# The entry of layer 1: first queries computed in their stacked rows, first keys stacked during the MLP, query chunks between the scores

**Profiler page.** One profiled execution on the slowest core, in us unless ns is written; L12 is line 12 of the kernel. 1 busy time (PEld: TensorE's weight loads), 2 busy tenths in 40 slices (PEclk: granted clock), 3 DMA queues, 4 the chain that ended last, 5 costly groups with the idle time before them and its releaser, 6 DMA issues. The chain is left out here.

```text
span 561.0 us, 9958 instructions; the slowest of 8 cores (555.7 to 561.0 us)
## 1 busy us (share of the span) xinstructions
PE 515.0 (92%) x3536; PEld 343.8 (61%) x3536; DVE 381.6 (68%) x1011; ACT 303.3 (54%) x410; POOL 275.2 (49%) x154
## 2 busy tenths in 40 slices
PE   3799999978899999999999989989999999999893
PEld 1688788867567676665488977655454545454331
DVE  0654235435687878762689864888898998998655
ACT  1422221114665756664042233159999899899970
POOL 0311113003897989986122012429769659677411
PEclk9799999996999999999999999969999999999997
DMA  7942179610553535720685735942241340400000
GB/s 192 291 154 73 39 170 198 146 62 10 135 123 86 136 91 129 161 93 3 222 271 182 212 97 75 180 105 32 31 59 16 46 52 9 45 2 1 1 1 37
DMA packets 28158, 55.64 MB, mean 99 GB/s; under 512 B 5597, under 2 KB 17694, under 8 KB 26190
## 3 DMA queue, kind: packets, MB, share of 16 engines
q1 hardware_dynamic: 20190, 47.75, 36.3%
q10 hardware_dynamic: 7920, 7.26, 5.0%
HBM read 36.11 MB, written 7.02 MB: 77 GB/s over the span
## 5 line engine op out<-in xcount | busy, mean ns | idle before, releaser
L1616 DVE CUSTOM_DVE_ANT_0 tile_b<-l_psR,maskN 128x400 f32<-128x400 f32 (+1 forms) x256 | 132.7, 570 | 19.4 <-PE l_psR L1715 18.5
L1531 POOL TENSOR_TENSOR l_pt<-l_pt,l_maskT 128x1024 f32<-128x1024 f32 x50 | 118.0, 2397 | 53.1 <-ACT l_pt L1571 53.1
L835 DVE TENSOR_REDUCE l_acc<-l_psR 128x1 f32<-128x424 f32 (+1 forms) x160 | 87.3, 590 | 26.6 <-PE l_psR L943 26.4
L682 POOL TENSOR_TENSOR l_pair_sums<-l_pt 128x1024 f32<-128x1024 f32 x31 | 73.7, 2381 | 37.9 <-ACT l_pt L772 37.5
L772 ACT ACTIVATE l_pt<-l_psB 128x1024 f32<-128x1024 f32 x64 | 65.6, 1026 | 29.4 <-PE l_psO L982 15.0
L1715 PE MATMUL l_psR<-split_w,qst 64*128 64x400 f32 (+1 forms) x256 | 74.7, 422 | 5.3 <-DVE l_acc L1616 2.7
L1586 ACT ACTIVATE l_pt<-l_pt 128x1024 f32<-128x1024 f32 (+1 forms) x73 | 75.6, 1063 | 1.2 <-POOL l_pt L1531 0.3
L1715 PEld LDWEIGHTS l_psR<-split_w,qst 64*128 64x128 f32 x256 | 38.5, 188 | 58.4 <-DVE l_acc L1616 48.1
L673 POOL TENSOR_TENSOR l_tok<-hT,l_tok 128x1024 fp32r<-128x1024 f32 (+1 forms) x9 | 18.3, 2030 | 86.2 <-ACT l_tok L748 86.2
L943 PE MATMUL l_psR<-l_kst,l_qst 128*128 128x424 f32 (+1 forms) x160 | 53.7, 392 | 6.3 <-issue 3.3
L1768 PE MATMUL l_psO<-l_pt,V 128*32 128x512 f32 (+1 forms) x416 | 58.7, 604 | 0.1
(11 more groups left out here) (157 smaller groups left out, 802.5 us busy)
## 6 DMA issues: line engine op xcount, KB each, us to landing
l_kst<-l_later_keys SPq DMA_DIRECT2D x36, 264.1 KB, 4.6
mid_w<-in_w SPq DMA_DIRECT2D x32, 256.0 KB, 3.6
l_later_keys<-tile_c ACTq DMA_DIRECT2D x24, 256.0 KB, 5.1
split_w<-proj SPq DMA_DIRECT2D x48, 100.1 KB, 3.8
l_kst<-proj SPq DMA_DIRECT2D x12, 264.1 KB, 4.7
l_qst<-proj SPq DMA_DIRECT2D x64, 32.0 KB, 2.5
maskN<-in_maskN SPq DMA_DIRECT2D x2, 800.5 KB, 8.6
hT<-in_ctxT SPq DMA_DIRECT2D x2, 800.0 KB, 17.5
```

Of the source, the lines that this page charges most:

```text
L682: pool.tensor_tensor(pair_sums[:, i, :], pt[:, (full - 1) % NPT0, :], pt[:, full % NPT0, :], ALU.add).then_inc(s_pairs, 1)
L835: dve.tensor_reduce(acc[:, h % 2, qt, c:c + 1], psR[:, ring[at] % NR, 0:w], AX.X, ALU.max).then_inc(s_red, 1)
L1531: pool.tensor_tensor(probabilities(n, r), probabilities(n, r), mask_of(t, r), ALU.add).then_inc(s_padd, 1)
L1616: dve.tensor_tensor_reduce(junk[:, n % 2, 0:hi - lo], bank(at)[:, 0:hi - lo], maskN[:, qt % QT, lo:hi], 1.0, -3e38, ALU.add, ALU.max, acc[ ...
```

**Timings so far.**

| | before |
|---|---|
| time, median | 563.1 us |
| time of the profiled execution | 562.79 us |
| span of the profiled execution, slowest core | 561.0 us |
| PE (TensorE) busy | 515.0 us, 92% |
| DVE (VectorE) busy | 381.6 us, 68% |
| ACT (ScalarE) busy | 303.3 us, 54% |
| POOL (GpSimd) busy | 275.2 us, 49% |

**Reference program.**

```python
q = hidden_state @ Wq + bq            # (b, 512, 512): 4 chunks of 128 columns
k = encoder_hidden_state @ Wk + bk    # (b, 1601, 128): 8 key heads of 16
v = encoder_hidden_state @ Wv + bv
...
scores = jnp.einsum('bkgld,bksd->bkgls', q, k) * scale
scores = scores + encoder_attention_mask[:, :, None, :, :]
attn = jax.nn.softmax(scores, axis=-1)
out = jnp.einsum('bkgls,bksd->bkgld', attn, v)
```

**Modification.** The queries of the first key head (stack slot 0) are computed with weights whose columns are placed so that the result lies in the stack's rows; ScalarE writes the high parts straight into `qst`, and VectorE subtracts to get the low rows. No DMA copies fill slot 0 for that head. The placed weights are an added input of 512 KB, loaded during the MLP; the first keys' copies are issued during the MLP as well, for which the split MLP weights `w2s` get a tile of their own. Two value tiles stand before the transposes and two after them. All four chunks of plain queries and five value tiles are now items between the scores. Masks are loaded ahead of the copies for key head 1, and the mask copies of ScalarE come after the second query chunk.

```diff
-EARLY_V, RAMP_V = 4, 4
-RAMP_Q = (2, 3)
+EARLY_V, GAP_V = 4, 4
+RAMP_V = T1 - EARLY_V - GAP_V
...
-    work = [("v", t) for t in range(T1 - RAMP_V, T1)]
-    for i, g in enumerate(RAMP_Q):
-        work[3 * i:3 * i] = [("q", g, 0), ("q", g, 1)]
+    q = [[("q", g, half) for half in range(2)] for g in range(KO)]
+    v = [("v", t) for t in range(T1 - RAMP_V, T1)]
+    work = q[0] + q[1] + v[:2] + q[2] + v[2:4] + q[3] + v[4:]
     out = []
     for item in plan:
+        if item[0] == "B":
+            out += work
+            work = []
...
-    split_w = keep["split_w"][:, 0:8 * D].rearrange("p (w a c n) -> p w a c n", w=2, a=2, c=2)
-    w1s, w2s = split_w[:, 0], split_w[:, 1]
+    w1s = keep["split_w"][:, 0:4 * D].rearrange("p (a c n) -> p a c n", a=2, c=2)
+    w2s = sb("w2s", [P, 2, 2, D], F32R)
+    wqp = keep["tile_b"][:, 2:4, :].rearrange("p a (j k n) -> p (a j) k n", j=2, k=2)
...
+            if f == NW:
+                sp.dma_start(wqp[:, :, :, :], ios["wqp"]).then_inc(s_wqp, 16)
+                sp.wait_ge(s_ones, 1)
+                sp.wait_ge(s_split, 4 - EARLY_J)
+                copy_keys(sp, kst, k1, 0, s_k1)
...
-        sp.wait_ge(s_ones, 1)
-        sp.wait_ge(s_split, 4 - EARLY_J)
-        copy_keys(sp, kst, k1, 0, s_k1)
-        sp.wait_ge(s_zeros, 1)
-        sp.wait_ge(s_split, kq[("Q", 1)])
-        copy_queries(sp, qst, q1, 0, s_stack, (0,))
...
+        pool.memset(kst[:, key_slot(0), :].bitcast(F32), 1.0).then_inc(s_ones, 1)
...
             elif k == "Q":
-                m = kq[item]
-                if m > 2:
-                    act.wait_ge(s_split, m - 2)
                 act.wait_ge(s_pre, 1)
-                for out in (q1[:, i, 0, :], val[:, m % 2, 0:L]):
-                    mm = act.activation(out, src[:, 0:L], ACT.Identity, bias=bqs[:, i:i + 1], scale=D1 ** -0.5)
-                mm.then_inc(s_sfree, 1)
+                act.wait_ge(s_split, 4 - EARLY_J)
+                act.activation(qst[:, 0, i * L:i * L + L], src[:, 0:L], ACT.Identity, bias=bqs[:, KO + i:KO + i + 1], scale=D1 ** -0.5)
+                act.activation(val[:, i, 0:L], src[:, 0:L], ACT.Identity, bias=bqs[:, KO + i:KO + i + 1], scale=D1 ** -0.5)\
+                   .then_inc(s_placed_hi, 1)
...
-        act.wait_ge(s_zeros, 1)
-        act.wait_ge(s_split, kq[("Q", 1)])
-        copy_queries(act, qst, q1, 0, s_stack, (1,))
...
-        dve.memset(qst[:, :, :].bitcast(F32), 0.0).then_inc(s_zeros, 1)
-        for t in range(EARLY_V, T1 - RAMP_V):
+        for t in range(EARLY_V, EARLY_V + GAP_V):
             values(t)
+        for j in range(2):
+            dve.wait_ge(s_placed_hi, j + 1)
+            for lo in (32, 96):
+                part = qst[lo:lo + 32, 0, j * L:j * L + L]
+                dve.tensor_tensor(part, val[lo:lo + 32, j, 0:L], part.bitcast(F32), ALU.subtract).then_inc(s_placed, 1)
...
         down(NF - 1)
+        for t in range(EARLY_V, EARLY_V + GAP_V // 2):
+            value(t)
 
         for q in range(QT):
             dst = bank_s(("XT", q))
@@ -1320,15 +1313,15 @@
             for ko in range(KO):
                 mm = pe.transpose(dst[:, ko * P:(ko + 1) * P], x1[:, q, ko * P:(ko + 1) * P], ident[:, :])
             mm.then_inc(s_s, 1)
+        for t in range(EARLY_V + GAP_V // 2, EARLY_V + GAP_V):
+            value(t)
         pe.wait_ge(s_sfree, na[("XT", QT - 1)])
-        pe.wait_ge(s_wq1, 16)
-        for g in range(KO - len(RAMP_Q)):
-            dst = bank_s(("Q", g))
+        pe.wait_ge(s_wqp, 16)
+        for j in range(2):
+            dst = bank_s(("Q", j))
             for ko in range(KO):
-                mm = pe.matmul(dst[:, 0:L], wq1[:, ko, g * P:(g + 1) * P], x1T[:, ko, :], start=(ko == 0), stop=(ko == KO - 1))
+                mm = pe.matmul(dst[:, 0:L], wqp[:, j * 2 + ko // 2, ko % 2, :], x1T[:, ko, :], start=(ko == 0), stop=(ko == KO - 1))
             mm.then_inc(s_s, 1)
-        for t in range(EARLY_V, T1 - RAMP_V):
-            value(t)
...
+def key_slot(kv):
+
+    return (kv + 2) % KSLOTS
...
     @block.sync
     def _(sp):
 
-        copy_queries(sp, qst, q1, 1, s_stack)
-        sp.wait_ge(s_ones, KSLOTS)
-        copy_keys(sp, kst, k1, 1, s_k)
         sp.dma_start(placed, ios["place"]).then_inc(s_place_in, 16)
         if RAW_LATE:
             sp.dma_start(free[:, 3, 0:2 * RAW_LATE * L].rearrange("p (t n) -> p t n", n=2 * L),
@@ -1482,16 +1479,21 @@
         if more:
             sp.dma_start(free[:, 1, 0:more * L].rearrange("p (t n) -> p t n", n=L), ios["maskT"][:, OWN_T:OWN_T + more, :]).then_inc(s_mt[1], 16)
         sp.dma_start(maskT[-1][0:rows(T1 - 1, N1), :], ios["maskL"]).then_inc(s_mt[2], 16)
-        copy_queries(sp, qst, q1, 2, s_stack)
+        sp.wait_ge(s_ones, 2)
+        copy_keys(sp, kst, k1, 1, s_k)
+        sp.wait_ge(s_zeros, 1)
+        sp.wait_ge(s_q, 2)
+        copy_queries(sp, qst, q1, 1, s_stack)
+        sp.wait_ge(s_ones, KSLOTS)
         copy_keys(sp, kst, k1, 2, s_k)
-        for p in range(3, SLOTS):
+        for p in range(2, SLOTS):
             copy_queries(sp, qst, q1, p, s_stack)
...
+        pool.memset(qst[:, 1:SLOTS, :].bitcast(F32), 0.0).then_inc(s_zeros, 1)
+        pool.memset(kst[:, key_slot(1), :].bitcast(F32), 1.0).then_inc(s_ones, 1)
+
+        def queries_low(g):
+
+            pool.wait_ge(s_ramped, ramp[("q", g, 1)])
+            pool.tensor_tensor(q1[:, g, 1, :], value, q1[:, g, 0, :].bitcast(F32), ALU.subtract).then_inc(s_q, 1)
+
+        queries_low(0)
+        queries_low(1)
+        pool.memset(kst[:, key_slot(2), :].bitcast(F32), 1.0).then_inc(s_ones, 1)
...
-        for i in range(len(PE_KT)):
-            act.wait_ge(s_low, i + 1)
-            act.activation(maskP[i][:, 0, :, :], raw[i].rearrange("p (a n) -> p a n", a=2), ACT.Copy).then_inc(s_mhi, 1)
...
+                if g == 1:
+                    for i in range(len(PE_KT)):
+                        act.wait_ge(s_low, i + 1)
+                        act.activation(maskP[i][:, 0, :, :], raw[i].rearrange("p (a n) -> p a n", a=2), ACT.Copy).then_inc(s_mhi, 1)
...
                 if qt == c == e == 0:
-                    pe.wait_ge(s_stack[s], 128 * (p // SLOTS) + 96)
+                    if p:
+                        pe.wait_ge(s_stack[s], 128 * (p // SLOTS) + 96 * (s > 0))
+                    else:
+                        pe.wait_ge(s_placed_hi, 2)
+                        pe.wait_ge(s_placed, 4)
                     pe.wait_ge(s_k[p % KSLOTS], 96 * (p // KSLOTS + 1))
                 pe.matmul(bank(item)[:, 0:CH1[c + 1] - CH1[c]], qst[half, s, qt * P:(qt + 1) * P],
-                          kst[half, p % KSLOTS, CH1[c]:CH1[c + 1]], start=True, stop=True).then_inc(s_a, 1)
+                          kst[half, key_slot(p), CH1[c]:CH1[c + 1]], start=True, stop=True).then_inc(s_a, 1)
...
+    placed_rows = np.array([16 * (r // 64) + r % 16 if r % 64 // 16 != 2 else -1 for r in range(P)])
+    wqp, bqp = np.zeros((P, KO, KO, P), np.float32), np.zeros((P, 2), np.float32)
+    wq1, bq1 = ktiles(heads_apart(a["L1_xattn_Wq"])), heads_apart(a["L1_xattn_bq"])
+    for j in range(2):
+        for r in np.nonzero(placed_rows >= 0)[0]:
+            wqp[:, j, :, r] = wq1[:, :, j * P + placed_rows[r]]
+            bqp[r, j] = bq1[j * P + placed_rows[r]]
+    wqp = np.ascontiguousarray(wqp[:, 0:2].reshape(P, 4, 2, P))
```

More of the change, by code:

```diff
@@ L103 @@
 CONST_AT, CONSTS = {}, 0
-for name, w in (("ident", P), ("sel", 128), ("b1", NF), ("bq1", KO), ("bk1", 1), ("bq0", KO), ("bk0", KO), ("tcol", 4)):
+for name, w in (("ident", P), ("sel", 128), ("b1", NF), ("bq1", KO), ("bk1", 1), ("bqp", 2), ("bq0", KO), ("bk0", KO), ("tcol", 4)):
     CONST_AT[name] = (CONSTS, w)
     CONSTS += w
-L1_SEMAPHORES = ["wo_in", "maskN_in", "bc_in", "stack_ones", "stack_zeros", "m_full", "a_full", "a_reduced",
+L1_SEMAPHORES = ["wo_in", "maskN_in", "bc_in", "stack_ones", "stack_zeros", "placed_hi", "placed_queries", "m_full", "a_full", "a_reduced",
                  "nmax", "max_hi", "max_hilo", "b_full", "masked", "exp", "pv", "maskP_bounded", "maskP_hi",
@@ L1043, in middle @@
     kst, qst = key_stacks(keep["split_w"]), keep["qst"]
-    s_ones, s_zeros = sem("l1_stack_ones"), sem("l1_stack_zeros")
+    s_ones, s_placed_hi, s_placed = sem("l1_stack_ones"), sem("l1_placed_hi"), sem("l1_placed_queries")
+    s_wqp = sem("mid_placed_weights_in")
     hb = sb("hb", [P, 2, L])
@@ L1066, in middle @@
     for_act = [("J", c) for c in range(EARLY_J, 4)] + [("T", q) for q in range(QT)] + [("H", f) for f in range(NF)] \
-        + [("XT", q) for q in range(QT)] + [("Q", g) for g in range(KO) if g not in RAMP_Q]
+        + [("XT", q) for q in range(QT)] + [("Q", j) for j in range(2)]
     for_dve = [("O", q) for q in range(QT)] + [("V", t) for t in range(T1 - RAMP_V)]
@@ L1070, in middle @@
     nv = {x: i + 1 for i, x in enumerate(for_dve)}
-    kq = {x: i + 1 for i, x in enumerate([x for x in for_act if x[0] in "JQ"])}
     block = ctx.enter_context(nc.Block())
@@ L1111, in _ @@
```

(36 more changed lines are left out.)

**Effect.** Run time went up by 2.2%.

The changed kernel took 576.5 us (median of four runs, 573.58 to 579.16) against 562.82, 563.1 and 566.35 us for the kernel before, measured beside it; the ratio is 1.0219 with a 95% interval of 1.0143 to 1.0294. It is slower; whether by more than 2% the interval leaves open. In some executions, of the kernel before as well, part of the cores shows a lower clock from layer 0 on, where the kernels do not differ: their times (here 619.38 us of the kernel before, most in the experiments, all of the first one) are left out of the totals, and as the profiled executions of the first three experiments are of this kind on some cores, stages are compared core by core.

A forecast was written before the change was run, and what follows sets the result against it. The prediction took TensorE and what feeds it, in the entry and first score pass, as the bound. Entry -1.2, scores +3.2 and clock -2.5 summed to -0.5 us: 562.6 us, range 558.5 to 566.

The forecast's parts named there:

- The step that failed: In the MLP: stacking the first keys there brings nothing more, since the queries' copies landed last; no time counted.
- Entry: Up to the first score matmul: values fill waits, no DMA copies ahead of the first score; -1.2 us.
- The gap ahead of the first score: After the last query matmul: ScalarE calls and VectorE subtractions replace the copies by DMA; about 2 us.
- +3.2 us of added TensorE work: First score pass: half chunks and a value add 5.7 us, of which slack takes up some 2.5.
- -2.5 for a clock that denser feeding keeps up: Thinly fed stretch up to the second pass: denser feeding mostly keeps the clock up; about 2.5 us back, largest doubt.
- the strongest way to slower: Clock falls anyway, perhaps in the gap before the first scores, doubled query work unpaid; 566 us, no separate chance.
- The rest: From the first matmul of the second pass on: the steady second pass stays unchanged.

The follow-up runs named there:

- the first one: Changed kernel with the wait for the keys' low part and the key copies moved behind the MLP's last weights; total time left out, so unmeasured.
- the first three experiments: Changed kernel with keys copied after the MLP's weights (no total); with keys split before mask clamps (1.0031); with late key copies and gap filled (561.44 us, one time).

**Why the prediction was wrong.**

**Main cause.** The weights of an MLP step were loaded too late. SyncE's DMA queue, which loads them, waits, in order, for the low part of the last keys, which GpSimd makes behind mask clamps that wait for a load. So on core 0 the weights were issued at 302.4 us instead of 284.6, TensorE stood 8.2 us, and the step behind the wait ran at a granted clock of 0.50 and took some 2 us more; the MLP took 50.5 to 54.1 us on the eight cores instead of 44. With that wait taken out of the weights' way, and the added weights still loaded, it took 43.9 to 44.2 us. With only GpSimd's order turned round, and the key copies still ahead of the weights, it took 42.7 to 43.5, and the kernel 566.1 to 566.8 us, 1.0031 times the kernel before instead of 1.0219.

**The step that failed.** The prediction put the first keys' copies, moved into the MLP, at nothing: "Stacking the first keys during the MLP brings nothing more". On the slowest core that move cost 10.1 us. The prediction counted what it would save and not what it stands in front of; it took the copies for hidden and never asked when the keys' low part is ready. The trace before held the answer: on core 0 GpSimd finished it at 295.2 us, and the weights behind it in the new order had gone out at 284.6.

**Entry, from the last hidden matmul of the MLP to the first score, forecast 1.2 us shorter.** The mechanism was right: values fill the waits and the DMA no longer stands ahead of the first score. It measured -1.6 to -3.5 us (15.1 to 16.9 before, 13.4 to 13.5 after); the larger figure belongs to cores whose clock had fallen in the old entry, where the two chunks of queries took 5.41 us instead of 3.72. The gap ahead of the first score was put at about 2 us and measured 2.25.

**First pass of scores, +3.2 us of added TensorE work and -2.5 for a clock that denser feeding keeps up.** Together they were +0.7; on the four cores that kept the full clock throughout it measured +2.4 (26.2 against 23.8). That the fall at the end of the pass would go away was right on those four. So the sum was mis-sized by 1.7 us even there, and the term that failed is the clock's. Windows of the whole first pass in the kernel before, on core 0 and then on core 5, with the granted clock third from the end:

```profile
344.50:368.30 23.80, 21.64 (x102) 13.77 (x102) 20.23 (x80) 6.14 (x15) 6.66 (x8) 0.93 0.72 133
342.00:365.80 23.80, 22.15 (x101) 14.37 (x101) 20.23 (x80) 6.22 (x15) 6.76 (x8) 0.86 0.72 134
```

Worked out from these means, core 0 spent 3.3 us at the lower level and core 5 spent 6.7, and both took 23.8; all eight cores took 23.8 to 23.9. Twice the time at the lower clock cost nothing that can be seen there, so nothing shows the 2.5 us that were to come back; with nothing coming back, the added work cost 2.4 us where 3.2 were forecast.

**The clock, named as the strongest way to slower and priced at 566 us.** It came about. Behind the gap the granted clock was 0.50, the level of 1.2 GHz, for 6 to 14 us on four of eight cores, and their first pass took 29.3 to 32.0 us. Since the slowest core sets the time, this is the second cause, up to 5.8 us on it. Filling the gap with matmuls whose results nobody reads, the late weights kept, held the first pass to 26.2 to 27.5 us and the kernel to 568.7 to 570.6; in all three kernels with the gap filled the clock stayed at 1.00 for the first 24 us on every core. The Trainium skill, in "TensorE: Matmul & The Clock Gate", section "HAM oscillation — how this bites in real kernels", says that a TensorE that keeps being starved swings between its two clock levels and pays for it. In kind the traces here agree, with 0.50 behind an empty gap and 1.00 behind the same gap filled, on the same core; here a single gap of 2.25 us was enough on 18 of 24 cores, and not on the other six. The price of 566 us was close for this loss alone: with GpSimd's order turned round and the gap left empty the kernel took 566.1 to 566.8. In part that is luck, as it counted some 3 us in the first pass where up to 8 came. What put the time beyond it was the MLP.

**Both repaired,** GpSimd's order turned round and the gap filled, the kernel took 562.98 and 564.45 us, no different from the kernel before. From slowest core to slowest core the MLP starts 0.7 us earlier and gives back 0.6, the entry 1.7 and the rest 0.3, and the first pass takes 3.7 more, for the queries computed twice and a clock that on this core still falls at its end. The two losses do not simply add: the late weights alone cost 0.8% (interval 0.35 to 1.24), the clock alone 0.3% (0.00 to 0.62), both together 2.2%. Why was not tested; in the changed kernel's profile the cores with the longest MLP (54.1 us) also had the longest first pass (32.0).

**The rest, from the first matmul of the second pass on, forecast unchanged.** On the same core it became 0.6 to 3.4 us shorter, and it goes with the clock at which the second pass begins. The first 12 us of the second pass on core 3, before and then changed:

```profile
367.20:379.20 12.00, 11.33 (x59) 7.67 (x59) 8.64 (x30) 7.16 (x8) 5.82 (x3) 0.62 0.29 94
372.90:384.90 12.00, 10.99 (x75) 6.25 (x75) 10.73 (x38) 10.93 (x12) 7.30 (x4) 1.00 0.27 90
```

On every core of the changed kernel and the experiments that shows 1.00 here, the rest took 179.6 to 179.8 us. Before the change all eight cores began the second pass at 0.50, with means of 0.62 to 0.88 over these 12 us, and took 181.2 to 183.1. This is read from the traces; no run changed it by itself. Which cores fall behind the gap stays open: all have the same gap, and the set changes from kernel to kernel.

**What to carry to other kernels.**

Moving a transfer to an earlier place in an in-order queue moves its waits there too: look up when each of them is met, and what stands behind it in the queue. Here a wait for GpSimd's result, which nobody had felt, was met at 298 us and held weights that used to leave at 284.6. When work that had covered a hand-over is moved away, the empty stretch can cost more in the clock of the dense stage behind it than in its own length: a gap of 2.25 us cost up to 5.8. And where the slowest of several cores sets the time, the unluckiest core pays. Ask too what the lower clock costs in the stage that runs at it: in the old first pass 3.3 or 6.7 us of it made no difference, behind the gap 14 us of it cost 5.8.

**What was not expected of the hardware.**

With the same program and the same 2.25 us gap, four cores went on at full clock and four at half for 6 to 14 us; with the gap filled no core fell to half there. Six copies of keys issued ahead of the MLP's weights (3.73 us of issue) did not lengthen the MLP at all: 42.7 to 43.5 us with them in front and their keys made early on GpSimd, 43.9 to 44.2 with them behind the weights.
